# First attention: the corrected exponential in two VectorE passes and one GpSimd pass, in place of three VectorE passes

## The diff under test

ScalarE makes exp first, then tanh, and its third pass now turns e into (1+e)/2 in PR instead of turning the tanh into (1-tanh)/2 in PN. VectorE's first pass makes -r from both, its second (2-r)(1+e)/2. GpSimd then subtracts 0.5 in place over 128x768, waits for that to be complete, and makes its selects. `step` makes an instruction signal its own engine's counter and has the engine wait for it.

```diff
@@ GpSimd
                         if precise:
                             pool.wait_ge(*s_exact.at(k + 1))
+                            step(pool, pool.tensor_scalar(PR[:, k % 3, :, :], PR[:, k % 3, :, :], 0.5, None, ALU.subtract))
@@ ScalarE
-                            step(act, act.activation(PN[:, k % 2, :, :], z, ACT.Tanh, scale=0.5 / DH ** 0.5))
-                            act.activation(PR[:, k % 3, :, :], z, ACT.Exp, scale=1.0 / DH ** 0.5)
-                            act.activation(PN[:, k % 2, :, :], PN[:, k % 2, :, :], ACT.Copy, bias=0.5,
-                                           scale=-0.5).then_inc(s_e.sem, 1)
+                            step(act, act.activation(PR[:, k % 3, :, :], z, ACT.Exp, scale=1.0 / DH ** 0.5))
+                            act.activation(PN[:, k % 2, :, :], z, ACT.Tanh, scale=0.5 / DH ** 0.5)
+                            act.activation(PR[:, k % 3, :, :], PR[:, k % 3, :, :], ACT.Copy, bias=0.5,
+                                           scale=0.5).then_inc(s_e.sem, 1)
@@ VectorE
-                    dve.scalar_tensor_tensor(pn, pr, 1.0, pn, ALU.add, ALU.mult).then_inc(s_near.sem, 1)
+                    dve.scalar_tensor_tensor(pn, pn, 1.0, pr, ALU.subtract, ALU.mult).then_inc(s_near.sem, 1)
                     if meanwhile:
                         maxima(*meanwhile, 0)
-                    dve.wait_ge(*s_near.at(2 * k + 1))
-                    dve.scalar_tensor_tensor(pr, pn, 2.0, pr, ALU.subtract, ALU.mult).then_inc(s_near.sem, 1)
+                    dve.wait_ge(*s_near.at(k + 1))
+                    dve.scalar_tensor_tensor(pr, pn, 2.0, pr, ALU.add, ALU.mult).then_inc(s_exact.sem, 1)
                     if meanwhile:
                         maxima(*meanwhile, 1)
-                    dve.wait_ge(*s_near.at(2 * k + 2))
-                    dve.scalar_tensor_tensor(pr, pn, 1.0, pr, ALU.subtract, ALU.add).then_inc(s_exact.sem, 1)
```

More of the change, by code:

```diff
@@ L340, in attention @@
             s_exact = signal("attention_exp_exact", B * G if precise else 0)
-            s_near = signal("attention_exp_near", 2 * B * G if precise else 0)
+            s_near = signal("attention_exp_near", B * G if precise else 0)
             s_pm = signal("attention_probs_masked", B * G)
```

## What the kernel has to compute

```python
q, k = apply_rope(q), apply_rope(k)
scores = jnp.einsum('bqhd,bkhd->bhqk', q, k) / math.sqrt(D)
causal = jnp.triu(jnp.full((S, S), -jnp.inf, dtype=x.dtype), k=1)
attn = jax.nn.softmax(scores + causal[None, None, :, :], axis=-1)
out = jnp.einsum('bhqk,bkhd->bqhd', attn, v).reshape(B, S, E)
```

## The kernel as it stood

| | us |
|---|---|
| median of 3 runs (lowest, highest) | 1080.63 (1075.24, 1084.15) |
| profiled execution: its time | 1070.86 |
| its span | 1068.9 |
| busy in the span: TensorE / VectorE / ScalarE / GpSimd | 837.3 / 643.7 / 306.3 / 239.4 |
| 32 selects' pairs of the first attention, GpSimd busy | 45.6 |
| VectorE's three exponential passes, busy | 30.7 + 32.0 + 31.1 |

### Profiler output for the unedited kernel

One profiled execution on the slowest core, in us unless ns is written; L12 is line 12 of the kernel. 1 busy time (PEld: TensorE's weight loads), 2 busy tenths in 40 slices (PEclk: granted clock), 3 DMA queues, 4 the chain that ended last, 5 costly groups with the idle time before them and its releaser, 6 DMA issues.

```text
span 1068.9 us, 12056 instructions
## 1 busy us (share of the span) xinstructions
PE 837.3 (78%) x4028; PEld 655.7 (61%) x4028; DVE 643.7 (60%) x1201; ACT 306.3 (29%) x465; POOL 239.4 (22%) x211
## 2 busy tenths in 40 slices
PE   2846787864533799999576777767789999999997
PEld 2634565543523578888365555646668888888885
DVE  7547685775668646656774323337746566566565
ACT  2116445361222322222151222233212222222221
POOL 5402131231200322232140212111112222222220
PEclk9966555655656899999888868868999999999999
DMA  3820405002001133332055055001033333443331
GB/s 120 96 24 1 55 8 61 1 1 88 21 1 30 30 104 122 107 103 88 25 65 55 2 60 61 2 1 47 30 101 109 111 103 103 115 118 111 103 103 59
DMA packets 34556, 67.90 MB, mean 64 GB/s; under 512 B 4857, under 2 KB 17547, under 8 KB 34523
## 3 DMA queue, kind: packets, MB, share of 16 engines
q1 hardware_dynamic: 34523, 67.48, 28.0%
HBM read 53.24 MB, written 1.38 MB: 51 GB/s over the span
## 4 chain that ended last, share of the span: by engine, by line
PE 62%; DVE 20%; DMA 8%; ACT 4%; issue 2%; SPq 2%; POOL 2%; DVEq 0%; ACTq 0%
PE PS L1516 27%; PE PS L1527 13%; DMA at_KS<-at_QKh 5%; PE PS L635 4%; PE PS L734 3%; DVE at_nm L515 2%; PE PS L696 2%; PE PS L700 2%; PE PS L719 2%; DVE Y L195 2%; POOL at_PR L409 2%; DVE at_PR L527 1%; PE PS L236 1%; SPq L607 1%; DVE at_PR L531 1%
## 5 line engine op out<-in xcount | busy, mean ns | idle before, releaser
L1447 POOL TENSOR_TENSOR m_WL<-m_raw,m_WH 128x768 fp32r<-128x768 f32 x54 | 110.2, 2042 | 359.8 <-ACT m_WH L1347 359.8
L1516 PE MATMUL PS<-YTh,m_WH 128*128 128x512 f32 x432 | 172.1, 398 | 0.7 <-DVE m_CT L1613 0.7
L1516 PE MATMUL PS<-YTh,m_WL 128*128 128x512 f32 x432 | 171.4, 397 | 0.0
L1516 PE MATMUL PS<-YTl,m_WH 128*128 128x512 f32 x432 | 171.0, 396 | 0.0
L409 POOL TENSOR_SCALAR_AFFINE_SELECT at_PR<-at_PR 128x256 f32<-128x256 f32 x128 | 70.1, 570 | 282.0 <-DVE at_PR L531 149.2
L1587 DVE TENSOR_TENSOR m_U<-PS,m_A 128x512 f32<-128x512 f32 x72 | 49.8, 691 | 113.0 <-PE PS L1516 110.8
L1527 PE MATMUL PS<-m_HH,m_WH 128*128 128x512 f32 x216 | 87.6, 405 | 15.6 <-DVE m_HL L1603 15.6
L515 DVE TENSOR_REDUCE at_nm<-PS 128x2 f32<-128x256 f32 (+1 forms) x128 | 64.1, 552 | 57.1 <-PE PS L700 56.9
L1516 PEld LDWEIGHTS PS<-YTh,m_WH 128*128 128x128 f32 x432 | 81.6, 189 | 20.8 <-issue 1.9
L1516 PEld LDWEIGHTS PS<-YTh,m_WL 128*128 128x128 f32 x432 | 81.5, 189 | 20.0
L1516 PEld LDWEIGHTS PS<-YTl,m_WH 128*128 128x128 f32 x432 | 81.6, 189 | 19.5
(11 more groups left out here) (230 smaller groups left out, 1575.3 us busy)
## 6 DMA issues: line engine op xcount, KB each, us to landing
m_CB<-comb SPq DMA_DIRECT2D x64, 256.0 KB, 3.8
m_raw<-in_moe_w SPq DMA_DIRECT2D x36, 384.0 KB, 4.1
m_CB<-comb SPq DMA_DIRECT2D x16, 512.0 KB, 3.9
m_raw<-in_moe_w SPq DMA_DIRECT2D x18, 385.0 KB, 4.1
at_QS<-at_QKh SPq DMA_DIRECT2D x8, 256.0 KB, 7.5
at_KS<-at_QKh SPq DMA_DIRECT2D x8, 256.0 KB, 18.1
at_QS<-at_QKh SPq DMA_DIRECT2D x16, 128.0 KB, 4.1
at_KS<-at_QKh SPq DMA_DIRECT2D x16, 128.0 KB, 8.0
```

Of the source, the lines that this page charges most:

```text
L1447: pool.tensor_tensor(WL[p][:], RAW[p][:, 0:WT], WH[p][:].bitcast(F32), ALU.subtract).then_inc(s_split, 1)
L1516: mm = pe.matmul(PS[:, 2 * hf + j, :], W[l][:, c:c + P], YT[r][:, k, 512 * hf:512 * hf + 512], start=m == 0, stop=m == 5)
```

## Measured

The edit cost 0.51% of the run time.

The median went from 1080.02 us (1072.02 to 1085.53) to 1084.73 us (1078.94 to 1091.43), 42 runs each: ratio 1.0051, 95% interval 1.0035 to 1.0067. The change made the kernel about half a per cent slower.

What follows compares the result with a forecast made beforehand. The prediction took a relay of ScalarE, VectorE, GpSimd and TensorE to bound the first attention. Removing 12.3 us and adding about 10, with some removed time covered by TensorE, gave -1.5 us: 1079 us, range 1069 to 1091.

Steps and rivals of the forecast that it cites:

- No engine is full; a relay of ScalarE, VectorE, GpSimd and TensorE sets the pace: First attention, about 80 to 250 us: each pair of heads passes engine to engine, setting the pace for most of it.
- One GpSimd pass over 768 elements takes 0.7 us: First attention: the added 128x768 pass, between VectorE and the products, estimated from a conversion at 0.92 ns an element.
- the sum: Whole kernel: 12.3 us removed, about 10 us added, some removed time lying where TensorE takes over; expected -1.5 us.
- nine steps: First attention: selects stand on the chain 9 times; each step grows by 0.7 to 1.5 us, together 6.5 to 13.
- The new pass may lose another 0.7 us to VectorE: First attention: GpSimd's added pass begins while VectorE runs passes over two SBUF operands, and may pay 0.7 us again.
- Of the removed VectorE pass only the pieces on the chain count, together 12.3 us: First attention: of 32 pieces of 0.97 us, 31 us busy, the chain holds 13, 12.3 us or 7.2%.
- GpSimd paces the relay at over 3.5 us a pair, half a microsecond more than before, 1096 us: First attention, rival: VectorE holds up nearly every GpSimd pass, over all 32 pairs; slower by over 1% had chance 0.18.

## Looking back

### Why the prediction was right and wrong

**The main cause.** The change is the sum of two large parts of opposite sign. Leaving GpSimd's subtraction out of the change gave 1049.9 us; adding such a pass to the three VectorE passes gave 1113.6 us; both were compared with the kernel before at 1076.7 us. So one VectorE pass less (with ScalarE's new order, which was not tested alone) gives 26.8 us, and one GpSimd pass more costs 36.9 us beside three VectorE passes. Set against the change's 1084.7 us, which comes from another series of runs, where the kernel before took 1080.0, the GpSimd pass costs 34.8 us beside two VectorE passes, and the VectorE pass is worth 28.9 beside the GpSimd pass. These are medians of four runs against seven; the ratios of the means give 23 and 40 us, each uncertain by 7. The traces agree: the first attention ends 28.6 us earlier without the GpSimd pass, 36.5 us later with it beside three, and 8.0 us later with the whole change. The time also follows the length of the GpSimd pass: with a copy of 0.82 us in place of the 2.13 us subtraction the kernel took 1062.1 us, with a third of the subtraction, 0.85 us, 1062.0 in one run. GpSimd's 2.1 us a pair buy off VectorE's 0.97 us, and a few microseconds of loss remain.

**No engine is full; a relay of ScalarE, VectorE, GpSimd and TensorE sets the pace.** Right for most of the stage, and it is why both parts are so large: after the change 18 of the 32 subtractions stand on the chain of waits.

**One GpSimd pass over 768 elements takes 0.7 us.** This is the step that failed first, and it turned the sign of the sum: the pass stood in it at about 10 us and cost 35 to 37. The prediction scaled a conversion of 128x2048 in 1.89 us. Measured: 2.13 us in the median, and 2.12 us with VectorE idle. The scaled row fits a copy, which took 0.82 us at the same place, and not arithmetic with a constant. A row of the profile before was nearer: GpSimd's two-input subtraction over 128x768 in the mixture of experts, 2.04 us on average. With 2.1 us in place of 0.7 the predicted sum would have been +7 to +13 us (nine steps of 2.1 to 2.8 us, less 12.3 for the VectorE pass). The Trainium skill, GPSIMD Engine Reference, section Engine selection, calls one-input work on GpSimd "roughly line-rate". The measurement differs for this subtraction: 2.5 ns an element, while VectorE's pass with two inputs took 0.96 us for 768, which is 1.25 ns.

**The new pass may lose another 0.7 us to VectorE.** Right in kind, small in weight: three of the 32 took 2.82 to 2.85 us, the longest 0.73 us over the median, but the mean is 2.19, so waiting for VectorE makes 0.07 us of it.

**Of the removed VectorE pass only the pieces on the chain count, together 12.3 us.** Too low by more than half: 26.8 us. The sum of pieces on the old chain was no bound, as other work on it shortened too. Adding the chain's pieces over the stage, for the kernel before and for the change without its GpSimd pass, VectorE's fell from 53.3 to 41.6 us. That looks like the predicted 12, but is a coincidence: its exponential passes fell by 19.7 us (36.1 to 16.4), and its maxima rose by 13.7 (7.0 to 20.7). GpSimd's fell from 16.0 to 3.7, as only three pairs' selects stand there instead of nine, and one select took 0.474 us on average instead of 0.735. TensorE's fell from 86.4 to 49.3, with a mean granted clock of 0.77 instead of 0.58. Of these 61 us some 36 came back as waits for loads, above all those that stack the next batch element's operands: with their issuing 2.8 us before and now 39.0. How much of the gain is the clock's alone and how much comes with the shorter relay was not separated: the two changed together.

**GpSimd paces the relay at over 3.5 us a pair, half a microsecond more than before, 1096 us.** The rival named for the other side is what happens in the last batch element, whose chain runs through GpSimd from 225 to 254 us at 3.2 to 4.1 us a pair. Its eight pairs take 4.2 us longer than before, half a microsecond each. The 1096 us were too high, because the other 24 pairs together lost only 4.3 us.

**The forecast.** 1079 us, 1.5 us less than before; measured 1084.7 us, half a per cent more, so the sign was wrong. That the range held the time was luck: both terms were far too small, and what was missing, some 15 us of gain and 25 of cost, largely cancelled. Predicted were about 12 us off against 10 on (nine steps of 0.7 to 1.5 us are 6.3 to 13.5, not 6.5 to 13, which changes nothing); measured were about 27 to 29 off against 35 to 37 on.

### What to carry to other kernels

A pass moved to another engine in the same relay is not off the path: price it by a row of that engine with the same operation and shape, since a conversion's rate misled by a factor of three here. The pieces of an operation on the chain don't bound what its removal gives: where each step waits for the last, shortening one step also sped GpSimd's selects and went with a higher TensorE clock. When a change adds one cost and removes another, run each half alone; here two parts of some 27 and 35 us all but cancelled.

### What the runs showed of the hardware

GpSimd subtracts a constant from 128x768 float32 in place in 2.13 us, and 128x256 in 0.85, while it copies 128x768 in 0.82.

GpSimd and VectorE delay each other, unevenly, by who comes first and by how much. Where VectorE's pass had begun first, the subtraction took 2.85 us instead of 2.12 (kernel after, timeline; in brackets the idle time before and what ended it):

```profile
103.02 0.95 DVE L524 SCALAR_TENSOR_TENSOR at_PN<-at_PN,at_PR 128x768 f32<-128x768 f32 x1
103.11 2.85 POOL L405 TENSOR_SCALAR at_PR<-at_PR 128x768 f32<-128x768 f32 x1
...
229.24 2.12 POOL L405 TENSOR_SCALAR at_PR<-at_PR 128x768 f32<-128x768 f32 x1
...
229.51 1.36 DVE L524 SCALAR_TENSOR_TENSOR at_PN<-at_PN,at_PR 128x768 f32<-128x768 f32 x1 [0.51 <-ACT at_PR L460]
```

The 0.73 us more is nearly what was left of VectorE's pass (0.86 us). Where GpSimd came first, it kept its 2.12 us, and this VectorE pass took 1.36 us instead of 0.95, done half a microsecond before GpSimd. The same trace shows that this holds for close starts alone: 14 of VectorE's first passes began 0.23 to 0.43 us into a subtraction, took 1.20 to 1.40 us and ended 1.62 to 1.64 us after its start; 11 that began 0.8 us or more into one took their usual 0.96 us. The Trainium skill, SBUF — State Buffer, section Who interferes with whom, says that a VectorE instruction with two SBUF inputs contends with a GpSimd instruction that reads SBUF. The trace agrees, with these numbers. The page's glossary calls the shared ports an exclusive lock, held for the whole instruction; the second pair and the 13 like it differ, since VectorE's pass began and ended inside GpSimd's.
